# A recommendation tower with a factorised CIN: other unit marks for the gathers that are paced by TensorE

## The chip, the cores and the metric

The kernel runs on one core of one Trainium2 chip. Its time is the device time of one execution in microseconds; three executions were timed, and one more was profiled. Five engines work side by side: TensorE (PE) multiplies matrices, VectorE (DVE) and ScalarE (ACT) do elementwise work, GpSimd (POOL) here issues the indirect DMAs that gather table rows, SyncE (SP) issues plain DMAs. They wait for each other through semaphores only.

## The reference, cut to what matters

For each of 2048 samples 26 ids select 26 rows of 32 floats. A compressed interaction network (CIN) of two layers mixes the products of all pairs of fields, its outputs are summed over the 32 components, and an MLP of three layers gives one number.

```python
e = stack([tbl_f[ids[:, f]] for f in range(26)], axis=1)          # (2048, 26, 32)
x1 = einsum('bik,bjk,hij->bhk', e, e, W1) + b1
x2 = einsum('bik,bjk,hij->bhk', x1, e, W2) + b2
z = sum(concatenate([x1, x2], axis=1), axis=-1)                    # (2048, 256)
h = relu(concatenate([z, dense_ctx], axis=1) @ W_top1 + b_top1)
h = relu(h @ W_top2 + b_top2)
y = h @ W_top3                                                     # (2048, 1)
```

Ten of the tables have 1000 or 1250 rows, the other sixteen 1250 to 125000.

## The kernel before, in words

The batch is cut into 16 tiles of 128 samples. After a set-up, in which the weights are turned into moments of pairs, each tile goes through these steps.

- **Short tables.** The ten shortest tables lie on the chip in three bf16 parts. SyncE loads the ids of a tile, repeated over 125 partitions (`load_ids_all`, L307, 1250 rows of 512 bytes, called at L338 once DVE has read the ids before); DVE turns them into `ids_left` (L419) and one-hot masks (`make_onehot`, L424); PE multiplies masks with tables (`short_rows`, L862, in two parts per tile); DVE adds the three parts into `emb` (`make_rows`, L435).
- **Long tables.** The other sixteen fields are fetched by sixteen indirect DMAs of GpSimd, each 128 rows of 128 bytes (`gather`, L363). `emb` has two buffers, so tile t writes over tile t-2.
- **Pairs.** DVE transposes `emb` in two halves (L604), each when its gathers have landed, and multiplies all pairs of fields (L613 and thirteen L615 per half). ACT copies the diagonal blocks (L690). PE takes pairs times diagonals in sixteen *units* of eight matmuls (`t_units`, L825), and `t_full` counts the units of all tiles. ACT moves each unit out (L706).
- **CIN and MLP.** DVE packs the moments (L549 to L567), PE does the CIN (L839, L845), layer 1 for two tiles at once (L884) and layer 2 (L903).

On PE the row matmuls for tile t+1 stand inside tile t's units, ahead of units 3 and 9 counted from 0, that is behind the third and the ninth; in tile 0 behind the ninth and the thirteenth. Layer 1 stands behind the eighth unit of odd tiles. Layer 2 and the CIN of the tile before follow the sixteenth.

DVE works one tile ahead of PE. In its tile T it does: rows, transposes, pairs (the first half once PE has done unit 8 of tile T-1, the second once it has done unit 16), `ids_left` and masks for tile T+1, then remainders, packing of tile T-1 and parts of the MLP.

GpSimd issues the gathers of tile t in order, once DVE has transposed tile t-2. Ahead of some of them it waits for `t_full`, the units that PE has done. With `done` = 16 (t-2), the first eleven of a tile wait for these units of tile t-2: 1, 2, 3, 5, 6, 8, 9, 11, 12, 14, 15. The other five wait for nothing further. Tiles 0 and 1 are not paced this way. A gather completes by adding to `gathered[n][0]` or `[1]`, one for each half of the fields.

Of the kernel before, what the change touches and what calls it, by code (L numbers as in the profile page):

```python
# [62 lines left out]
UNITS = GROUPS // UNIT  # L63
# [47 lines left out]
PER_BANK = 5  # L111


PACED = 11


def short_fields(rows):
# [4 lines left out]
def build(nc, dense_ctx, ids, short_ids, tables, W_top1, b_top1, W_top2, b_top2, W_top3, W1, b1, W2, b2, out):  # L122
    ctx = ExitStack()
    with ctx:
# [3 lines left out]
        def sem(name):  # L128
            return ctx.enter_context(nc.semaphore(name))
# [123 lines left out]
        t_full, t_out = sem("t_full"), sem("t_out")  # L253
# [90 lines left out]
        @block.gpsimd  # L344
        def _(eng):
            eng.memset(ident[:, :], 0.0).then_inc(ident_zero, 1)
            eng.wait_ge(ident_zero, 1)
            eng.affine_select(out=ident[:, :], in_=ident[:, :], compare_op=ALU.not_equal, fill=1.0, base=0,
                              pattern=[[-1, NP]], channel_multiplier=1).then_inc(ident_ready, 1)

            for size, n in enumerate(CHUNKS):
                eng.iota(first_row_int[:, size:size + 1], pattern=[[0, 1]], base=0, channel_multiplier=n).then_inc(rows_known, 1)

            def gather(t, paced_by, marks):

                n = t % 2
                fields = [f for f in range(F) if f not in SHORT]
                for j, f in enumerate(fields):
                    mark = marks(j)
                    if mark > 0 and (j == 0 or mark > marks(j - 1)):  # L360
                        eng.wait_ge(paced_by, mark)
                        eng.nop(nofuse=True)
                    eng.indirect_dma_start(  # L363
                        emb[n][:, f * K:(f + 1) * K], None, tables[f],
                        bass.IndirectOffsetOnAxis(ap=idx[:, t * F + f:t * F + f + 1], axis=0),
                    ).then_inc(gathered[n][f // HF], 16)

            eng.wait_ge(idx_in, 16)
            eng.nop(nofuse=True)
            gather(0, prep_full, lambda j: 0)  # L370
            gather(1, prep_full, lambda j: AFTER_W2T + HF + 2 * j)
            for t in range(2, TILES):
                eng.wait_ge(embT_ready, 2 * (t - 1))
                gather(t, t_full, lambda j, done=UNITS * (t - 2): done + 1 + min(j, PACED) * UNITS // PACED if j < PACED else 0)

        @block.vector
        def _(eng):
# [382 lines left out]
        def _(eng):  # L760
# [20 lines left out]
            def make_v():  # L781

                eng.wait_ge(b1_in, 32)
                for n, (columns, _) in enumerate(v_jobs, AFTER_MOVED):
                    free_bank(n)
                    if n == AFTER_MOVED + JOBS_W1:
                        eng.wait_ge(extra_ready, 1)
                    if n == AFTER_V0:
                        eng.wait_ge(extra_ready, 2)
                    for a, (what, c, third, rows) in enumerate(columns):  # L790
                        dst = prep_bank(n)[0:rows, a * H:(a + 1) * H]
                        if what == "one":
                            last = nc.tensor.matmul(dst, w1p[:, c, 0:rows], ident[:, :], start=True, stop=True)  # L793
                        elif what == "cross":
                            last = nc.tensor.matmul(dst, w1s[c][:, HF + third, 0:rows], ident[:, :], start=True, stop=True)
                        else:
                            y_local = third + HF * (what == "other")
                            m = HF * c + third if what == "own" else HF * (1 - c) + third
                            nc.tensor.matmul(dst, w1p[:, c, 0:rows], w2T[:, m, :], start=True, stop=False)  # L799
                            pr = min(rows, NPAIR)  # L800
                            last = nc.tensor.matmul(prep_bank(n)[0:pr, a * H:(a + 1) * H], extra[c][:, y_local, 0:pr],  # L801
                                                    ident[:, :], start=False, stop=True)
                    last.then_inc(prep_full, 1)
# [160 lines left out]
```

## Time and profile before

| | us |
|---|---|
| three timed executions | 568.76, 571.32, 575.03 |
| their median | 571.32 |
| profiled execution, its time | 574.61 |
| profiled execution, its span | 572.6 |
| DMA traffic over the span | 20.05 MB, of it 4.21 MB by GpSimd's gathers |

The span runs from the first to the last instruction of the profiled execution, and the starts of rows are counted from its beginning. L363 is line 363 of the kernel. PE's instructions overlap, so its busy time is not its work at peak. An idle time stands in square brackets behind an instruction, with what ended it ("issue": nothing that the profile shows). Between two gathers of GpSimd that wait for nothing there are always some 0.30 us.

### The profile page before, as it was taken

How to read it: one execution, taken by the hardware profiler on the slowest of the kernel's cores; microseconds unless marked ns; L12 is line 12 of the kernel's file. 1: busy time of each engine (PE TensorE's matmuls, PEld its weight loads, DVE VectorE, ACT ScalarE, POOL GpSimd, SP SyncE). 2: the span in 40 equal slices, each digit the busy share in tenths (PEclk: the TensorE clock that was granted, in tenths of full speed). 3: DMA queues.
4: the chain of work that ended last, by engine and by line, in shares of the span. 5: the costliest groups of instructions: out<-in, count | busy, mean ns of one | idle time of the engine just before them, and what ended most of it. 6: DMA issues, size and time to landing. Idle time of an engine off the chain costs nothing.

```text
span 572.6 us, 13787 instructions
## 1 busy us (share of the span) xinstructions
PE 503.2 (88%) x5388; PEld 494.4 (86%) x5388; DVE 465.0 (81%) x1283; ACT 329.9 (58%) x524; POOL 379.7 (66%) x264
## 2 busy tenths in 40 slices
PE   2907789669997999999989999999899989999675
PEld 2706789669997999999989999999899989999675
DVE  4479991798978898989898999998999899975331
ACT  5801377738673756575657565666566656768001
POOL 6750294788787888787878888878787878500000
PEclk9956799779998999999999999999999999999978
DMA  7441112031413131313131314030304040000000
GB/s 212 93 99 36 42 21 40 7 41 21 45 20 43 24 43 22 46 20 45 22 44 22 41 20 48 15 50 13 50 14 50 12 50 15 11 2 1 0 1 1
DMA packets 31811, 20.05 MB, mean 35 GB/s; under 512 B 4968, under 2 KB 31213, under 8 KB 31648
## 3 DMA queue, kind: packets, MB, share of 16 engines
q0 software_dynamic: 8192, 4.21, 11.2%
q1 hardware_dynamic: 23584, 15.37, 10.7%
q8 instruction: 22, 0.36, 0.3%
q14 instruction: 13, 0.11, 0.1%
HBM read 19.56 MB, written 0.01 MB: 34 GB/s over the span
## 4 chain that ended last, share of the span: by engine, by line
PE 55%; DVE 25%; DMA 11%; issue 3%; SPq 2%; ACT 2%; POOL 1%; DVEq 0%; POOLq 0%; ACTq 0%
PE psum L825 22%; DVE work L615 11%; PE psum L845 11%; PE psum L862 9%; DMA emb<-in_tbl,idx 7%; DVE onehot L424 6%; DMA ids_all<-in_short_ids 4%; PE psum L884 4%; PE psum L903 3%; SPq L315 2%; PE psum L839 2%; PE psum L799 2%; PE psum L801 2%; DVE ids_left L419 1%; POOL emb L363 1%
## 5 line engine op out<-in xcount | busy, mean ns | idle before, releaser
L363 POOL DMA_INDIRECT emb<-in_tbl,idx x256 | 378.9, 1480 | 116.8 <-issue 65.9
L706 ACT COPY t_area<-psum 109x432 f32<-109x432 f32 x256 | 206.8, 935 | 77.3 <-PE psum L825 75.6
L825 PE MATMUL psum<-diag,work 128*109 128x108 f32 x2048 | 210.2, 262 | 4.8 <-DVE work L615 4.6
L825 PEld LDWEIGHTS psum<-diag,work 128*109 128x109 f32 x2048 | 204.4, 178 | 5.2 <-DVE work L615 4.8
L615 DVE TENSOR_TENSOR work<-embT 128x32 f32<-128x32 f32 (+12 forms) x416 | 129.3, 387 | 0.0
L862 PE MATMUL psum<-table_parts,onehot 125*128 125x96 bf16 x1440 | 71.5, 213 | 30.8 <-DVE onehot L424 30.7
L862 PEld LDWEIGHTS psum<-table_parts,onehot 125*128 125x128 bf16 x1440 | 68.9, 102 | 32.5 <-DVE onehot L424 32.5
L690 ACT COPY diag<-embT 32x416 f32<-32x416 f32 x128 | 70.3, 549 | 2.1 <-DVE embT L604 0.5
L845 PE MATMUL psum<-t_area,v 128*128 128x128 f32 x608 | 70.5, 275 | 0.0
L845 PEld LDWEIGHTS psum<-t_area,v 128*128 128x128 f32 x608 | 69.3, 192 | 0.0
L424 DVE TENSOR_SCALAR onehot<-ids_left 125x1280 bf16<-125x1280 bf16 (+1 forms) x160 | 60.9, 452 | 0.5
L713 ACT CAST z_hi<-psum 128x128 fp32r<-128x128 f32 x16 | 4.3, 266 | 84.9 <-PE psum L845 84.9
L845 PE MATMUL psum<-work,v 124*128 124x128 f32 x384 | 45.5, 275 | 0.0
L549 DVE COPY work<-t_area 28x1536 f32<-28x1536 f32 x32 | 32.4, 1014 | 15.1 <-PE psum L845 14.4
L845 PEld LDWEIGHTS psum<-work,v 124*128 124x128 f32 x384 | 44.2, 192 | 0.0
L677 ACT COPY v<-psum 64x128 f32<-64x128 f32 (+17 forms) x56 | 17.8, 342 | 40.9 <-PE psum L793 25.6
L604 DVE STREAM_TRANSPOSE embT<-emb 128x416 f32<-128x416 f32 x32 | 30.5, 981 | 13.3 <-DMA emb<-in_tbl,idx 11.4
L435 DVE TENSOR_REDUCE emb<-psum 128x96 f32<-128x288 f32 (+2 forms) x80 | 23.3, 349 | 21.7 <-PE psum L862 21.6
L567 DVE COPY t_area<-t_area 64x1664 f32<-64x1664 f32 (+2 forms) x48 | 28.8, 651 | 0.6
L561 DVE COPY work<-t_area 13x512 f32<-13x512 f32 (+1 forms) x64 | 26.7, 417 | 0.9
L799 PE MATMUL psum<-t_area 128*92 128x128 f32 (+13 forms) x104 | 21.8, 295 | 4.9 <-DVE onehot L517 3.3
L721 ACT ACTIVATE h_hi<-psum 128x512 fp32r<-128x512 f32 x16 | 9.8, 613 | 23.3 <-PE psum L884 20.8
(93 smaller groups left out, 468.9 us busy)
## 6 DMA issues: line engine op xcount, KB each, us to landing
ids_all<-in_short_ids SPq DMA_DIRECT2D x16, 625.0 KB
emb<-in_tbl,idx POOLq DMA_INDIRECT x256, 4.0
t_area<-in_L_rec_W SPq DMA_DIRECT2D x1, 1664.0 KB, 8.6
onehot<-in_tbl SPq DMA_DIRECT2D x5, 156.2 KB
t_area<-in_tbl SPq DMA_DIRECT2D x5, 125.0 KB
t_area<-in_W_top SPq DMA_DIRECT2D x1, 512.0 KB, 6.1
work<-in_W_top SPq DMA_DIRECT2D x1, 512.0 KB, 3.7
t_area<-in_L_rec_W SPq DMA_DIRECT2D x1, 338.0 KB, 3.2
```

Of the source, the lines that this page charges most:

```text
L363: eng.indirect_dma_start(emb[n][:, f * K:(f + 1) * K], None, tables[f], bass.IndirectOffsetOnAxis(ap=idx[:, t * F + f:t * F + f + 1], axis=0),
L424: last = nc.vector.tensor_scalar(onehot[:, ONEHOT_AT[c]:ONEHOT_AT[c + 1], :], ids_left[:, BY_CHUNK[c]:SHORTS, :], float(c), None, ALU.is_e ...
L549: nc.vector.tensor_copy(packs[first:first + UPPER, P28:P28 + N28, :], tsum[upper, n, other_at:other_at + N28, :])
L567: last = nc.vector.tensor_copy(tsum[LOW:2 * LOW, n, dst:dst + count, :], tsum[0:LOW, n, src:src + count, :])
L604: nc.vector.transpose(e[:, :, c * HF:(c + 1) * HF].rearrange("p g m -> p m g"), emb[n][:, c * HF * K:(c + 1) * HF * K].rearrange("p (m k) ...
L615: last = nc.vector.tensor_tensor(pairs[:, half, :, :, tri(r):tri(r) + r + 1], halves[:, g, :, 0:r + 1], halves[:, g, :, r:r + 1].broadcast ...
L690: last = nc.scalar.copy(diag[part, g, q, 0:F], embT[n][part, g, :])
L706: nc.scalar.copy(dst, src).then_inc(t_out, 1)
L799: nc.tensor.matmul(dst, w1p[:, c, 0:rows], w2T[:, m, :], start=True, stop=False)
L825: last = nc.tensor.matmul(dst[:, :, c * TS:(c + 1) * TS], pairs[:, half, g % HALF, c, :], diag[:, g, :, :], start=True, stop=True)
L845: last = nc.tensor.matmul(z_ps[:, NP:2 * NP], v[0:rows, s, :], src[0:rows, slot, :], start=(a == 0), stop=(a == len(terms) - 1))
L862: last = nc.tensor.matmul(rows_ps(t, part)[:, j * PARTS * K:(j + 1) * PARTS * K], onehot[:, ONEHOT_AT[c] + o - BY_CHUNK[c], :], table_part ...
```

## The change

The list of units for which the gathers of tiles 2 to 15 wait is written out. The first seven gathers wait for units 4, 6, 7, 10, 11, 13 and 14 of tile t-2, the eighth for unit 16. The eight behind it have the same mark as the eighth, so no wait is issued for them, but they stand behind it in the queue. A wait is issued with a nop where the mark is higher than that of the gather before, which makes eight waits a tile where there were eleven.

```diff
-PACED = 11
+MARKS = (4, 6, 7, 10, 11, 13, 14, 16)
+
+
+def mark_of(j):
+
+    return MARKS[min(j, len(MARKS) - 1)]
...
             for t in range(2, TILES):
                 eng.wait_ge(embT_ready, 2 * (t - 1))
-                gather(t, t_full, lambda j, done=UNITS * (t - 2): done + 1 + min(j, PACED) * UNITS // PACED if j < PACED else 0)
+                gather(t, t_full, lambda j, done=UNITS * (t - 2): done + mark_of(j))
```

## Rows read from the trace of the kernel before

**Rows 1.** The page: its first line and part 1, busy time by engine.
```profile
span 572.6 us, 13787 instructions
...
PE 503.2 (88%) x5388; PEld 494.4 (86%) x5388; DVE 465.0 (81%) x1283; ACT 329.9 (58%) x524; POOL 379.7 (66%) x264
```

**Rows 2.** The waits: who waited for whom, us in total, times, longest.
```profile
PE psum L862 <- DVE onehot L424: 30.7, 8, 14.3
...
DVE embT L604 <- DMA emb<-in_tbl,idx: 11.4, 9, 3.4
```

**Rows 3.** The chain that ended last, in order of time: start, us, what.
```profile
321.89 10.74 DMA emb<-in_tbl,idx
...
441.92 4.27 DMA emb<-in_tbl,idx
...
457.88 2.58 DVE onehot L424 x7
```

**Rows 4.** Timeline of PE, units and row matmuls: start, us, line, operation, idle before.
```profile
103.87 2.51 PE L825 MATMUL psum<-diag,work 128*109 128x108 f32 x24
...
302.59 5.58 PE L825 MATMUL psum<-diag,work 128*109 128x108 f32 x56
...
441.45 5.58 PE L825 MATMUL psum<-diag,work 128*109 128x108 f32 x56
...
460.51 2.21 PE L862 MATMUL psum<-table_parts,onehot 125*128 125x96 bf16 x48 [1.56 <-DVE onehot L424]
```

**Rows 5.** Timeline of DVE: first pair copies, transposes, ids_left.
```profile
106.71 0.27 DVE L613 COPY work<-embT 128x208 f32<-128x208 f32 x1
...
133.86 0.27 DVE L613 COPY work<-embT 128x208 f32<-128x208 f32 x1
...
306.32 0.37 DVE L613 COPY work<-embT 128x208 f32<-128x208 f32 x1
...
333.76 0.27 DVE L613 COPY work<-embT 128x208 f32<-128x208 f32 x1
...
362.14 0.27 DVE L613 COPY work<-embT 128x208 f32<-128x208 f32 x1
...
446.22 0.98 DVE L604 STREAM_TRANSPOSE embT<-emb 128x416 f32<-128x416 f32 x1 [1.65 <-DMA emb<-in_tbl,idx]
447.33 0.27 DVE L613 COPY work<-embT 128x208 f32<-128x208 f32 x1
...
455.60 1.01 DVE L419 TENSOR_SCALAR ids_left<-ids_all,first_row 125x640 bf16<-125x640 int32 x2
...
474.97 0.99 DVE L604 STREAM_TRANSPOSE embT<-emb 128x416 f32<-128x416 f32 x1 [0.64 <-DMA emb<-in_tbl,idx]
475.99 0.44 DVE L613 COPY work<-embT 128x208 f32<-128x208 f32 x1
```

**Rows 6.** Timeline of POOL, gathers of tile 14, numbers 4, 5, 14 and 15.
```profile
448.19 8.54 POOL L363 DMA_INDIRECT emb<-in_tbl,idx  x1 [0.31 <-issue]
457.04 1.04 POOL L363 DMA_INDIRECT emb<-in_tbl,idx  x1 [0.30 <-issue]
...
470.39 0.95 POOL L363 DMA_INDIRECT emb<-in_tbl,idx  x1 [0.30 <-issue]
471.64 0.95 POOL L363 DMA_INDIRECT emb<-in_tbl,idx  x1 [0.30 <-issue]
```

**Rows 7.** DMA queues from 456 to 474.5 us: packets, MB, share of 16 engines.
```profile
q0 software_dynamic: 384, 0.20, 20.2%
q1 hardware_dynamic: 1255, 0.64, 18.9%
```

**Rows 8.** Timeline of POOL: a gather of tile 2 that waits for PE.
```profile
105.62 0.95 POOL L363 DMA_INDIRECT emb<-in_tbl,idx  x1 [1.94 <-PE psum L825]
```

**Rows 9.** Timeline of POOL during the pairs of the tile that begins at 277.36.
```profile
278.29 1.03 POOL L363 DMA_INDIRECT emb<-in_tbl,idx  x1 [0.30 <-issue]
...
283.54 3.44 POOL L363 DMA_INDIRECT emb<-in_tbl,idx  x1 [0.30 <-issue]
```

## The prediction

> **What bounds the kernel now.** I read the page's first line and part 1, then the waits, then the chain in order of time, and last the timelines of GpSimd (POOL), VectorE (DVE) and TensorE (PE) side by side. PE is busy for 503 of 572.6 us, DVE for 465, POOL for 380 [rows 1]: near a bound, but not one engine's alone. The waits name what is lost: 30.7 us of PE for the one-hot masks of L424 (14.3 of it once, in the set-up), and 11.4 us of DVE's transposes for gathers [rows 2]. The chain joins them: gather, landing, transpose L604, pair products L615, L419, masks L424, and then the row matmuls L862 [rows 3]. So for every second tile the landing of its sixteen gathers sets the pace, and PE waits 1.56 us for what follows [rows 4]. In the other tiles PE's own queue sets it: the transposes wait 0.64 us at most.
>
> I measure by *turns*, from DVE's first pair copy L613 of one tile to that of the next. They start at 106.71, 133.86, 306.32, 333.76, 362.14, 447.33 and 475.99 [rows 5], among others: turns of 27.15, 27.44, 28.38 and 28.66 us. The transpose at 446.22, last of the turn that ends at 447.33, waited 1.65 us for a landing [rows 5]; without that wait a turn of 28.4 would be one of 26.8.
>
> **What holds the landing.** Two things. First, a gather costs POOL 0.95 us and 0.30 of gap, but one in each turn is stuck: 8.54 us from 448.19 [rows 6], ending at 456.73, 0.1 us after the second L419 (455.60 plus 1.01, [rows 5]). Whichever gather starts a little into L615 waits until L615 and L419 are over. From 457.04, nine gathers need 13.35 us (to 470.39), 1.48 each [rows 6], as DVE goes on with masks and packing. Second, L419 lets SyncE load the next ids_all. Its 1255 packets lie beside the gathers: hardware_dynamic carries 18.9% and software_dynamic 20.2% of the 16 DMA engines over 18.5 us [rows 7]. In the turn from 306.32 the last gather started at 321.89, yet the chain has it land 10.74 us later, at 332.6; from 447.33 it started at 471.64, 3.33 us before its transpose [rows 3, 5, 6]. Measured from the turn's start the last landing is at about 26.3 with the one, 27.6 with the other. When the gathers start matters much less than that they lie beside ids_all.
>
> Counting 16 records a tile back from the last gather, the stuck one is number (from 0) 11 of tile 2, 10 of tile 9, 8 of tile 10, 4 of tile 14. So 5, 6, 8 and 12 gathers, the stuck one included, end after L419 in the turns from 106.71, 306.32, 333.76 and 447.33.
>
> **The change, part by part.** It adds no instruction to speak of: eight waits with a nop in place of eleven. The gap ahead of a gather is 0.30 us with a wait that has long been met and without one, so three fewer are worth nothing. Behind a gather's wait on POOL's queue stand only later gathers; for them waits DVE's L604, and behind that pairs, masks and L862. SyncE's loads follow L419 and aren't moved past.
>
> *Where the new marks bind.* A gather of tile t waits for units of tile t-2. The first five wait for units 4, 6, 7, 10, 11 where 1, 2, 3, 5, 6 did; numbers 5 and 6 for 13 and 14 (before 8, 9); from 7 on all wait for unit 16. Mostly POOL is already later than that. Tile 14's number 4 starts at 448.19, its number 7 at 460.00 or later, and unit 16 of tile 12 ended at 447.03 (441.45+5.58) [rows 4, 6]. So in the late-running turns nothing moves: cost 0, hidden behind POOL's own lateness. Where POOL is early it binds. In tile 2 number 9 waits today for unit 14 of tile 0 and starts at 105.62, after 1.94 us idle [rows 8]. Units 14 to 16 take PE from 103.87 for 2.51 us [rows 4], so unit 14 ends at about 104.7, the gather starts 0.9 us behind, and unit 16 ends at 106.38. Number 7 then starts at about 107.3, half a microsecond into the pairs. It or number 8 is stuck instead of 11. Tile 9: ten are through before the stuck one; with unit 16 of tile 7 ending at 308.2 (302.59+5.58, [rows 4]) number 6 or 7 is stuck.
>
> *Price.* These two turns then look like that from 333.76, which has 8 gathers ending after L419 and takes 28.38 us: 28.4-27.15 = 1.2 and 28.4-27.44 = 1.0 us. The turns that have 8 to 12 already keep their length. POOL starts a few gathers later in its backlog, so it reaches its worst place (number 4 stuck, 28.66) a turn or two sooner: 0.3 us. Sum: +2.5 us. Bounds of each: the delay costs nothing below (a turn where PE's row matmuls come last anyway); above, the first costs 1.5 (28.66-27.15) and the second 1.2.
>
> The Trainium skill (SBUF — State Buffer, the box on engine ports) says that DVE instructions with two SBUF inputs or in a 2-port mode and GpSimd take one pair of ports as an exclusive lock, whole instructions long. The trace's stuck gather agrees (8.54 us). By that rule alone, nine gathers set free just as L615 begins would be the worst moment to choose.
>
> *Gathers that pass.* From 277.36 on, gathers ran at 1.03 us all through the first L615, and only the one at 283.54 was stuck, for 3.44 us [rows 9]. Nineteen gathers lie between that one and the stuck one before it; in common turns it is 15. So POOL falls behind by one a turn, and such a turn gives it back. It happened three times in 14. The change can shift which turns these are; I price that at 0 and keep it for the range.
>
> **Sum.** The profiled execution has a span of 572.6 us (its time 574.6); with +2.5, 577.1. It stands 3.3 above the median 571.3, so the forecast is 571.3+2.5 = 573.8.
>
> **Rivals.**
> 1. *No change at all* (571.3): POOL's lateness covers every mark, or PE covers the two turns. For it: the 12 us by which number 7 of tile 14 is behind its mark [rows 4, 6]. Against: DVE waits idle on landings, so what's late shows. Chance 0.2.
> 2. *Slower for good* (580): marks plus stuck gather throw POOL back so far that number 3 is stuck. Then a turn is 9.71 (447.33 to 457.04) + 13.35 + 2x1.25 + 3.33 + 1.02 (474.97 to 475.99) = 29.9, or 1.5 more than 28.4. In six of twelve turns +9, so 580.3. It decides once POOL no longer gets its passing turns. That is also what the rule in the skill makes likely. Against: a longer turn gives POOL more gathers, so it corrects itself. Chance 0.18.
> 3. *Faster*: a pause in POOL changes the phase, so that gathers pass L615 as at 277 in most turns, or the next tile's early gathers no longer lie beside ids_all and the last landing. If all six late turns lose their 1.65 us: 9.9, so 561.4; half of it, 566.4. It decides once the 11.4 us of DVE's waiting [rows 2] fall below about 6. Against: in the turn from 447.33 no gather of the next tile lay beside it until late, and it still took 28.66. Chance 0.14.
> The forecast has 0.48.
>
> **Range and chances.** The three runs before lie from 568.8 to 575.0. The range goes from 567.5 (forecast less this spread and part of rival 3) to 580.0 (rival 2 in half the turns). About 1% (5.7 us) is what a measurement of this kernel can tell from no change. Faster by over 1% is the greater part of rival 3, 0.13; slower by over 1% (over 577.0) is rival 2 with a tail of the forecast, 0.20; within 1%, 0.67.
>
> **What would show it.** Right: gather 7 of tile 2 starts at 107 or later; 8 or more gathers end after L419 in every turn; the first turn is 28.4; DVE's wait for landings rises from 11.4 to about 14. Wrong: turns with short stuck gathers (3 to 5 us) become common, or the first turn keeps 27.2 though its gathers come later (then PE's rows covered it), or turns of 29.9 appear.

## The result, and the profile after

| us | before | after |
|---|---|---|
| median of ten timed executions | 571.73 (565.86 to 576.21) | 580.28 (575.72 to 583.13) |
| profiled execution, span | 572.6 | 580.0 |

The ratio is 1.0189 (95% interval 1.0141 to 1.0237): slower by 8.6 us in the medians, by 7.4 us between the two profiled spans. The direction was forecast; the forecast size was 2.5 us, and 580.28 lies just above the range. A ratio is made only from the executions within 1.5% of a kernel's fastest one, so where a kernel scatters widely it differs from the ratio of the medians (here 1.015).

First the page of the changed kernel (first line, part 1) and its waits. Lines of the code have moved by five: L368 is the gather, L609 the transposes, L618 and L620 the pairs, L424 and L429 ids_left and masks, L830 the units, L867 the row matmuls.
```profile
span 580.0 us, 13745 instructions
...
PE 505.1 (87%) x5388; PEld 496.4 (86%) x5388; DVE 464.5 (80%) x1283; ACT 329.5 (57%) x524; POOL 365.8 (63%) x264
```
```profile
PE psum L867 <- DVE onehot L429: 33.8, 8, 13.5
...
POOL emb L368 <- PE psum L830: 30.3, 41, 5.4
...
DVE embT L609 <- DMA emb<-in_tbl,idx: 14.3, 8, 3.5
```
Against [rows 2], DVE's wait for landings rose from 11.4 to 14.3 us and PE's for masks from 30.7 to 33.8. GpSimd's wait for units is 30.3 us, the longest one 5.4. In the waits of the kernel before it was this:
```profile
POOL emb L363 <- PE psum L825: 19.2, 50, 1.9
```
The longest one is the place to look. The timeline of GpSimd, from the gathers of tile 9, numbers 2 to 6 (start, us, idle before):
```profile
300.26 0.94 POOL L368 DMA_INDIRECT emb<-in_tbl,idx  x1 [0.30 <-issue]
306.65 0.95 POOL L368 DMA_INDIRECT emb<-in_tbl,idx  x1 [5.45 <-PE psum L830]
307.90 0.94 POOL L368 DMA_INDIRECT emb<-in_tbl,idx  x1 [0.30 <-issue]
309.15 8.27 POOL L368 DMA_INDIRECT emb<-in_tbl,idx  x1 [0.30 <-PE psum L830]
317.73 1.05 POOL L368 DMA_INDIRECT emb<-in_tbl,idx  x1 [0.30 <-issue]
```
GpSimd was early here: in the turn from 277.88 all its gathers had passed the pairs. Then number 3 waited 5.45 us for unit 10, numbers 4 and 5 followed, and 5 was stuck until 317.42. Eleven gathers were left to end after ids_left. In the kernel before, at the same place, number 10 was stuck and six ended after ids_left. So the mark that bound here is unit 10 at number 3, and not unit 16 at number 7.

DVE's timeline shows the turns (the first pair copy starts one):
```profile
277.88 0.27 DVE L618 COPY work<-embT 128x208 f32<-128x208 f32 x1
...
308.02 0.27 DVE L618 COPY work<-embT 128x208 f32<-128x208 f32 x1
...
335.86 1.03 DVE L609 STREAM_TRANSPOSE embT<-emb 128x416 f32<-128x416 f32 x1 [2.13 <-DMA emb<-in_tbl,idx]
337.02 0.27 DVE L618 COPY work<-embT 128x208 f32<-128x208 f32 x1
```
The turn of tile 8 takes 29.00 us where it took 27.44 (306.32 to 333.76, [rows 5]), with 2.13 us of waiting for the landing. The turn of tile 7 takes 30.14 where it took 28.96 (277.36 to 306.32), and here it is not a gather. PE's timeline, and the stretches with the granted clock (columns: us, PE busy, PEld, DVE, ACT, POOL, clock, DMA share, GB/s):
```profile
291.47 3.52 PE L867 MATMUL psum<-table_parts,onehot 125*128 125x96 bf16 x48 [2.22 <-DVE onehot L429]
294.79 4.39 PE L830 MATMUL psum<-diag,work 128*109 128x108 f32 x40
```
```profile
292.20:295.60 3.40, 3.40 (x40) 3.40 (x39) 3.30 (x9) 0.00 (x0) 2.79 (x3) 0.52 0.41 36
295.60:299.00 3.40, 3.40 (x39) 3.40 (x37) 3.27 (x9) 2.86 (x4) 1.30 (x3) 1.00 0.40 53
350.20:353.60 3.40, 3.37 (x44) 3.37 (x45) 3.31 (x10) 0.00 (x0) 2.79 (x3) 0.51 0.39 44
...
190.00:500.00 310.00, 298.97 (x3382) 297.95 (x3381) 282.15 (x742) 195.26 (x290) 246.11 (x171) 0.98 0.23 30
```
PE takes up work again at 291.47, after 2.22 us of waiting for the masks. From 292.20 to 295.60 the granted clock was 0.52, which is the lower level (1.2 GHz) for nearly all of it, and in the next stretch 1.00. The 48 row matmuls took 3.52 us instead of the 2.21 of [rows 4]. The same happens behind the waits that end at 350.23 (2.08 us) and at 466.82 (2.80 us), but not behind the one that ends at 234.16 (2.04 us). In the kernel before the clock is whole from 190 to 500 us, though PE waited 2.04 us there too, until 290.76:
```profile
190.00:500.00 310.00, 302.24 (x3487) 301.39 (x3486) 289.16 (x757) 201.36 (x299) 255.19 (x172) 1.00 0.23 30
```

So the 7.3 us between the starts of the last turn (502.67 and 509.98) come from two kinds of turn. I add up the turns of tiles 1 to 14: the seven even ones are 3.2 us longer together (196.4 to 199.6), mostly by landings; the seven odd ones 4.5 us (199.6 to 204.1), of which those of tiles 7, 9 and 13, with the clock's fall, have 3.0 and that of tile 11, with a late landing, 1.2. The first turn starts 0.5 us sooner.

### The profile page after: what moved, and what is told of

Same layout as the page of the kernel before. It is cut to its first block, busy times and chain, and to the rows that moved or that the text cites. A ratio compares the mean times of both kernels' runs of the same rounds, so it can differ in the third digit from the quotient of the medians.

```text
span 580.0 us, 13745 instructions
## 1 busy us (share of the span) xinstructions
PE 505.1 (87%) x5388; PEld 496.4 (86%) x5388; DVE 464.5 (80%) x1283; ACT 329.5 (57%) x524; POOL 365.8 (63%) x264
## 3 DMA queue, kind: packets, MB, share of 16 engines
q1 hardware_dynamic: 23584, 15.37, 10.4%
q0 software_dynamic: 8192, 4.21, 10.4%
## 4 chain that ended last, share of the span: by engine, by line
PE 53%; DVE 23%; DMA 7%; POOL 7%; issue 5%; SPq 3%; ACT 2%; DVEq 0%; POOLq 0%; ACTq 0%
PE psum L830 20%; PE psum L850 11%; DVE work L620 10%; PE psum L867 8%; POOL emb L368 7%; DVE onehot L429 5%; PE psum L889 4%; DMA emb<-in_tbl,idx 4%; DMA ids_all<-in_short_ids 3%; PE psum L908 3%; SPq L320 2%; PE psum L844 2%; PE psum L804 2%; PE psum L806 2%; DVE ids_left L424 1%
## 5 line engine op out<-in xcount | busy, mean ns | idle before, releaser
L368 POOL DMA_INDIRECT emb<-in_tbl,idx x256 | 365.0, 1426 | 140.2 <-issue 78.1
L830 PE MATMUL psum<-diag,work 128*109 128x108 f32 x2048 | 209.6, 262 | 4.9 <-DVE work L620 4.7
L830 PEld LDWEIGHTS psum<-diag,work 128*109 128x109 f32 x2048 | 203.9, 178 | 5.2 <-DVE work L620 4.9
L620 DVE TENSOR_TENSOR work<-embT 128x32 f32<-128x32 f32 (+12 forms) x416 | 129.4, 388 | 0.0
L867 PE MATMUL psum<-table_parts,onehot 125*128 125x96 bf16 x1440 | 75.8, 219 | 33.9 <-DVE onehot L429 33.8
L867 PEld LDWEIGHTS psum<-table_parts,onehot 125*128 125x128 bf16 x1440 | 73.0, 106 | 35.7 <-DVE onehot L429 35.5
L429 DVE TENSOR_SCALAR onehot<-ids_left 125x1280 bf16<-125x1280 bf16 (+1 forms) x160 | 61.4, 455 | 0.5
L554 DVE COPY work<-t_area 28x1536 f32<-28x1536 f32 x32 | 31.9, 997 | 15.0 <-PE psum L850 14.3
L609 DVE STREAM_TRANSPOSE embT<-emb 128x416 f32<-128x416 f32 x32 | 30.4, 985 | 16.3 <-DMA emb<-in_tbl,idx 14.3
L572 DVE COPY t_area<-t_area 64x1664 f32<-64x1664 f32 (+2 forms) x48 | 28.2, 639 | 0.6
L566 DVE COPY work<-t_area 13x512 f32<-13x512 f32 (+1 forms) x64 | 26.6, 416 | 0.9
L587 DVE SCALAR_TENSOR_TENSOR h_lo<-psum,h_hi 128x512 fp32r<-128x512 f32 x16 | 11.1, 691 | 18.4 <-ACT h_hi L726 18.2
```

The source lines that it names most:

```text
L368: eng.indirect_dma_start(emb[n][:, f * K:(f + 1) * K], None, tables[f], bass.IndirectOffsetOnAxis(ap=idx[:, t * F + f:t * F + f + 1], axis=0),
L429: last = nc.vector.tensor_scalar(onehot[:, ONEHOT_AT[c]:ONEHOT_AT[c + 1], :], ids_left[:, BY_CHUNK[c]:SHORTS, :], float(c), None, ALU.is_e ...
L554: nc.vector.tensor_copy(packs[first:first + UPPER, P28:P28 + N28, :], tsum[upper, n, other_at:other_at + N28, :])
L572: last = nc.vector.tensor_copy(tsum[LOW:2 * LOW, n, dst:dst + count, :], tsum[0:LOW, n, src:src + count, :])
L609: nc.vector.transpose(e[:, :, c * HF:(c + 1) * HF].rearrange("p g m -> p m g"), emb[n][:, c * HF * K:(c + 1) * HF * K].rearrange("p (m k) ...
L620: last = nc.vector.tensor_tensor(pairs[:, half, :, :, tri(r):tri(r) + r + 1], halves[:, g, :, 0:r + 1], halves[:, g, :, r:r + 1].broadcast ...
```

## The experiments

Medians are of 6 to 12 executions each. A ratio is to the kernel before, which was timed again beside each group of kernels, with medians of 569.6 to 571.7. Differences to the changed kernel's 580.28 are therefore between groups.

**Which marks cost.** All of these change `MARKS` alone; a number past the end takes the last mark.

```diff
-MARKS = (4, 6, 7, 10, 11, 13, 14, 16)
+MARKS = (4, 6, 7, 7, 7, 8, 9, 11, 12, 14, 15, 15)
```


> Only the first three marks are the new ones (4, 6, 7); numbers 3 to 10 wait as in the kernel before, 11 to 15 for nothing. Theory A (the mark of unit 10 for gather number 3 stops GpSimd from working ahead across layer 1, so that number 5 is the stuck one in nearly every second turn): no more than 2 us above the kernel before, 571 to 574. Theory B (nine gathers behind the last unit): also 571 to 574. Theory C (the first marks matter, since every later gather queues behind them): 576 to 581.

573.74 us, ratio 1.0058 (1.0013 to 1.0104). The first three marks cost little.

```diff
+MARKS = (1, 2, 3, 10, 11, 13, 14, 14, 14, 14, 15, 15)
```


> Only numbers 3 to 6 have the new marks (units 10, 11, 13, 14); the first three wait for units 1, 2, 3, numbers 7 to 9 find unit 14 already met, 10 waits for 15, the rest for nothing. Theory A: most of the loss is here, 577 to 581, with number 5 stuck in the turns where layer 1 lies between units 8 and 9. Theory B: 571 to 574. Theory C: 571 to 574.

580.75 us in the median. Five of its six executions lie between 579.6 and 583.0 and one at 569.0, so there is no ratio to give; as far as it goes, theory A's 577 to 581.

```diff
+MARKS = (1, 2, 3, 5, 6, 8, 9, 16)
```


> Only the tail is new: numbers 0 to 6 wait as in the kernel before (units 1, 2, 3, 5, 6, 8, 9), number 7 and all behind it for unit 16. Theory A: 571 to 575, since with POOL late the mark of unit 16 has long been met. Theory B: 577 to 581, with 9 or more gathers after ids_left in every turn.

580.7 us, ratio 1.0198 (1.0137 to 1.0259). Theory A alone said 571 to 575 here, theory B alone said 571 to 574 for the middle marks. Both fell as they stood: each half costs about the whole, and together they don't cost twice.

```diff
+MARKS = (1,)
```


> Every gather of a tile waits only for unit 1 of the tile two before. Theory A: GpSimd can work further ahead than in the kernel before, so no slower than it, 566 to 573, with stuck numbers above 5. If instead the pacing protects something (gathers beside ids_all, or beside the row matmuls): 574 to 580.

569.65 us (the kernel before beside it: 570.57), ratio 0.9865 (0.9778 to 0.9952). Three of its seven executions lie at 561 to 563, the other four at 570 to 571. No pacing is needed; without it the kernel is no slower, and if anything a little ahead. Its waits:
```profile
DVE embT L609 <- DMA emb<-in_tbl,idx: 5.9, 5, 1.8
...
POOL emb L368 <- PE psum L830: 0.9, 3, 0.3
```

**The theory that took their place** (G): any mark that keeps GpSimd from having issued more than some seven gathers of a tile when DVE's pairs begin costs about the same, wherever it stands, and one that allows fewer costs more. Two sizes of the tail, with all other marks gone:

```diff
+MARKS = (1, 1, 1, 1, 1, 1, 1, 1, 1, 1, 16)
```


> Gathers 0 to 9 of a tile wait for unit 1 only, 10 to 15 for unit 16. Theory G (what costs is how little GpSimd may have issued when the pairs begin: a mark caps its lead, and a turn ends late with 8 or more gathers after ids_left): 6 to 8 gathers at least after ids_left, so near the kernel without marks, 569 to 573. If any wait for unit 16 cost, however many stand behind it: 577 to 581.

570.51 us, ratio 1.0016 (0.9976 to 1.0057).

```diff
+MARKS = (1, 1, 1, 1, 16)
```


> Gathers 0 to 3 wait for unit 1 only, 4 to 15 for unit 16. Theory G: 12 or more after ids_left in every turn, GpSimd's own issue becomes the bound, turns of 28.8 to 29.9: 584 to 592. If the loss saturates with nine gathers behind the last unit: 579 to 582.

586.91 us, ratio 1.0335 (1.0282 to 1.0387). Six, nine and twelve gathers behind the last unit: 570.5, 580.7, 586.9. The waits of the last one:
```profile
POOL emb L368 <- PE psum L830: 32.9, 12, 11.2
...
DVE embT L609 <- DMA emb<-in_tbl,idx: 21.7, 11, 3.5
```
And the smallest edit, one mark:

```diff
+MARKS = (1, 2, 3, 10, 10, 10, 10, 11, 12, 14, 15, 15)
```


> Marks of the kernel before, except that gather number 3 waits for unit 10 instead of 5 (and 4 to 6 stand behind it, their own marks already met); 7 to 10 wait for units 11, 12, 14, 15. Theory G (the lead that is allowed when the pairs begin): number 3 can start at earliest 1.6 us ahead of the pairs in every second turn, so number 5 is stuck there, and the time is that of the middle marks, 578 to 582. If the later marks are needed too: 571 to 575.

581.67 us, ratio 1.0265 (1.0199 to 1.0331). Moving gather number 3 from unit 5 to unit 10, with 4 to 6 behind it, costs by itself what the whole change costs. Three gathers of its tile 7, numbers 2 to 4, in GpSimd's timeline, the last of them stuck:
```profile
248.31 0.94 POOL L368 DMA_INDIRECT emb<-in_tbl,idx  x1 [0.30 <-issue]
249.55 0.94 POOL L368 DMA_INDIRECT emb<-in_tbl,idx  x1 [0.30 <-PE psum L830]
250.80 8.30 POOL L368 DMA_INDIRECT emb<-in_tbl,idx  x1 [0.30 <-issue]
```
I expected number 5 to be the stuck one. In the turns of tiles 3 to 7 it was number 4: the lead was lost in tile 2's turn and not won back for five tiles.

Turn lengths in us of four even tiles in each kernel's profile, with the gathers of the next tile that ended after ids_left, counted in each timeline:

| kernel | tile 6 | tile 8 | tile 10 | tile 12 |
|---|---|---|---|---|
| first three marks | 26.7 (6) | 26.4 (2) | 26.5 (4) | 26.7 (4) |
| tail of six | 28.3 (8) | 26.8 (6) | 28.6 (8) | 26.7 (2) |
| unit 1 only | 28.7 (8) | 26.9 (4) | 28.0 (7) | 28.4 (8) |
| before | 28.4 (11) | 27.4 (6) | 28.5 (9) | 28.5 (11) |
| middle marks | 28.6 (8) | 28.4 (8) | 28.4 (8) | 29.2 (11) |
| number 3 alone | 29.4 (12) | 29.0 (10) | 26.3 (5) | 28.9 (10) |
| tail of nine | 28.7 (9) | 29.2 (9) | 28.4 (9) | 28.9 (9) |
| after | 28.5 (11) | 29.0 (11) | 28.6 (11) | 28.8 (11) |
| tail of twelve | 28.9 (12) | 29.2 (12) | 29.7 (9) | 29.0 (12) |

With six or fewer left, an even turn is 26.3 to 27.4 us, near the 26.8 that the prediction gave as its floor; with eight or more it is 28.3 or longer, whichever marks brought the count about.

**Does ids_all hold the landing?** From tile 2 on it is loaded into 16 partitions only:

```diff
             def load_ids_all(t):
...
+                if not (isinstance(t, int) and t < 2):
+                    eng.dma_start(ids_all[0:16, :, :], src.broadcast_to([16, SHORTS, NP])).then_inc(ids_in, 16)
+                    return
```


> The changed kernel, but from tile 2 on each load of ids_all fills 16 partitions instead of 125 (160 rows of 512 bytes instead of 1250); the masks of the short tables are then wrong for most rows, the work on every engine is the same. Theory D (a late gather costs because it lies beside ids_all on the DMA engines): the last landing comes 3 to 4 us after its gather starts in every turn, every second turn falls to the 26.6 us that DVE and PE need, and the time falls to 560 to 567 although 9 or more gathers still follow ids_left. Theory E (GpSimd's issue itself is what is late): the time stays at 578 to 581.

571.06 us: 9.2 less than the changed kernel's 580.28, and between the two forecasts.

> The kernel before with the same short loads of ids_all. Theory D: 558 to 565, within 3 us of the changed kernel with the same loads, so that the marks cost little once ids_all is out of the way. Theory E: 569 to 573, still 8 below the changed one.

563.8 us: 5.8 less than the kernel before beside it (569.62). That is a difference of medians: the ratio is 1.0003 (0.9947 to 1.0058), set against the few executions of the kernel before near its fastest, which was a lone 558.8 in this group. So for the kernel before the gain rests on the medians, on the turns below and on the wide load further on. Theory D is half right. The load holds landings up; but with it out of the way the marks still cost 7 us, so its second number, "within 3 us", was wrong. The even turns of tiles 6 to 12 tell why, in both kernels with short loads: at 7 to 11 gathers after ids_left a turn is now 26.6 to 26.7 us, without a wait for a landing, but with 13 it is 28.9 to 29.1. There GpSimd's own issue comes last: in the changed kernel's turn of 29.06 us the last gather starts at 439.67, 2.3 us before the transpose that waited 2.20 us for it.

The two profiles without this edit hold such a case as well. In the turn of tile 14 there is no ids_all left to load. It has 9 gathers after ids_left in the kernel before and 11 in the changed one, and takes 26.7 and 27.2 us, with 0 and 0.55 us of waiting for a landing, where the other even turns with as many take 28.2 to 29.0.

**Bytes or descriptors?** The ids of a tile are laid out one behind the other, so that a row of 5120 bytes is read for each of 128 partitions. This is the kernel's own computation, with the same output.

```diff
-        ids_all = sb("ids_all", [CHUNK, SHORTS, NP], int32)
+        ids_all = sb("ids_all", [NP, SHORTS, NP], int32)
...
-                src = short_ids[:, bass.ts(t, NP)].rearrange("(o j) b -> o j b", o=1)
-                eng.dma_start(ids_all[:, :, :], src.broadcast_to([CHUNK, SHORTS, NP])).then_inc(ids_in, 16)
+                src = short_ids[t:t + 1, :]
+                eng.dma_start(ids_all[:, :, :].rearrange("p j b -> p (j b)"), src.broadcast_to([NP, SHORTS * NP])).then_inc(ids_in, 16)
...
-    inputs["short_ids"] = by_tile.transpose(2, 1, 0).reshape(SHORTS, B)
+    inputs["short_ids"] = by_tile.transpose(1, 2, 0).reshape(TILES, SHORTS * NP)
```


> The changed kernel with ids_all loaded as 128 rows of 5120 bytes instead of 1250 rows of 512 bytes (the ids of a tile laid out one behind the other, three more partitions filled). Same bytes, same result. If what delays a late gather is the number of descriptors beside it and not the bytes: as with the short loads, 567 to 573. If it is the bytes: 578 to 581.

569.9 us, ratio 0.9975 (0.9921 to 1.003), 10.4 less than the changed kernel.

> The same load of ids_all, and gathers that wait for unit 1 only. Descriptors: 558 to 564, ahead of both kernels, and close to the one before with the short loads (564). Bytes: 568 to 571, as without marks.

560.41 us, ratio 0.9852 (0.9797 to 0.9907).

> The kernel before with ids_all loaded as 128 rows of 5120 bytes. Theory G with the landing out of the way: only GpSimd's own issue is left, so between the two others with that load, 560 to 566.

560.17 us, ratio 0.9864 (0.9805 to 0.9923). The first line is the DMA queue's in 413 to 430 us of this last kernel, a stretch that begins with such a load, and then come DVE's transposes and first pair copies:
```profile
q1 hardware_dynamic: 144, 0.66, 10.8%
```
```profile
373.33 1.80 DVE L604 STREAM_TRANSPOSE embT<-emb 128x416 f32<-128x416 f32 x2
375.26 0.27 DVE L613 COPY work<-embT 128x208 f32<-128x208 f32 x1
...
401.63 1.78 DVE L604 STREAM_TRANSPOSE embT<-emb 128x416 f32<-128x416 f32 x2 [0.22 <-DVE emb L435]
403.54 0.27 DVE L613 COPY work<-embT 128x208 f32<-128x208 f32 x1
```
0.66 MB in 144 packets, against 1255 for 0.64 MB in [rows 7], and no wait for a landing at either tile, with 10 and 12 gathers after ids_left. (The next turn has 13, and there DVE waits 2.28 us.) As many bytes, and the effect is gone up to 12: it was the many small descriptors, each of them one row, and not the bytes. What about them does it isn't separated. The short way is that the wide load is over sooner: 134 of its 144 packets lie in the first 3.2 us, while of the 1255 only 990 have passed after 13.4 us, and the late gathers then have the engines to themselves. Both kernels with this load and loose marks beat the kernel before by 1.4 to 1.5%, and the two are alike, so the old marks cost nothing measurable. The changed marks still cost 9.7 us over the old ones (569.9 against 560.17).

**More partitions alone** made it worse. The only edit is that the rows of 512 bytes go to 128 partitions instead of 125.

> The changed kernel with ids_all loaded into 128 partitions instead of 125, still rows of 512 bytes (1280 of them). Loads of 1250 rows show 1255 packets, as if 5 engines carried them with one closing packet each. If it is the few engines that hold the last gather up: 1296 packets, the load done in 6 to 8 us instead of 16, and 568 to 572. If it is the number of descriptors: 577 to 581.

608.33 us, ratio 1.0709 (1.0648 to 1.077), and no expectation held. The DMA queue in 456 to 485 us, and PE's waits for nothing that the profile shows:
```profile
q1 hardware_dynamic: 1296, 0.66, 7.2%
```
```profile
PE psum L830 <- issue: 11.5, 3, 5.4
...
PE psum L867 <- issue: 6.2, 1, 6.2
```
1296 packets are 1280 and 16, where 1255 were 1250 and 5; that fits a load spread over 16 DMA engines instead of 5, which the profile doesn't name. It wasn't done sooner for it: after 17.4 us 1248 of the 1296 had passed. DVE waited 27.6 us for landings, and PE stood still 17.7 us in the midst of its own units and row matmuls. What PE lacked there stays open. That packets of a load on every engine hold up something PE needs is a guess.

**The clock.** Six matmuls of 480 columns keep PE busy ahead of its wait for masks, in the first part of the row matmuls of odd tiles from 3 on; they write to a bank that the row matmuls then fill. So that the bank is free, PE waits for the rows before (`rows_ready`) ahead of them and not behind the masks.

```diff
...
+            if warm:
+                eng.wait_ge(rows_ready, t)
+                for _ in range(6):
+                    nc.tensor.matmul(rows_ps(t, part)[0:PARTS * K, :], table_parts[:, 0].rearrange("p a k -> p (a k)"),
+                                     table_parts[:, 0:PER_BANK].rearrange("p c a k -> p (c a k)"), start=True, stop=True)
             eng.wait_ge(onehot_ready, t + 1)
...
```


> The changed kernel with six added matmuls of 480 columns ahead of PE's wait for the masks in every odd tile from 3 on, where PE idles about 2 us; their output is overwritten. Theory F (part of the loss is PE's clock falling to the lower level for 3.4 us after that idle time): no such fall between 200 and 500 us, and 3 to 5 us less, 575 to 578. Without it: 580 or, where the added work is not hidden, more.

578.66 us (574.24 to 581.9), 1.6 less than the changed kernel's median and just above theory F's 575 to 578. The ratio, 1.0285 (1.0235 to 1.0336), shows no gain over the changed kernel's 1.0189; it is set against the same lone fastest execution as above. The clock is whole in its profile:
```profile
200.00:500.00 300.00, 296.38 (x3404) 292.84 (x3403) 277.88 (x728) 191.79 (x284) 241.01 (x171) 1.00 0.25 31
```


> The kernel before with the same added matmuls. Its profile shows no fall of the clock between 200 and 500 us. Theory F: no gain, 570 to 573; a loss of up to 3 us if the matmuls are not hidden in the wait.

573.25 us (570.83 to 577.16), ratio 1.0208 (1.013 to 1.0285), 3.6 more than before in the medians; the added work isn't hidden there. If it costs as much in the changed kernel, the clock's falls were worth some 5 us; but 1.6 us of net gain lies within the scatter, so this is in keeping with theory F and doesn't show it.

## Why the prediction was wrong

**Right.** What bounds the kernel: landings set the even turns, PE's queue the odd ones, and a late gather comes back as PE's wait for masks. The wait for landings was forecast at about 14 us and is 14.3. Number 7 of tile 2 now starts behind unit 16, at 106.7. The sign was right. The three nops fewer were put at nothing, and no run sets them apart.

**Wrong: "in the late-running turns nothing moves: cost 0".** I read GpSimd's lateness off one execution and took it for a property of the kernel. It is a running balance. GpSimd loses about one gather in a common turn and wins back three to five in a turn where its gathers pass through the pairs. The kernel before keeps what it has won for several turns: 6, 8, 9, 10, 11, 12 gathers after ids_left in tiles 8 to 13. A mark that allows number 3 no sooner than 1.4 us ahead of the pairs takes it away at once: 11 in tile 8, after a turn with all gathers through. That is the term that I had at 0, a second time under "gathers that pass"; one mark of this kind costs 12 us by itself (581.67 against 569.6 beside it). The profile that I read it from had a time of 574.61, where ten timed executions run from 565.86 to 576.21: perhaps one with less lead to lose than most, which a single profile can't show.

**Wrong: the two priced turns.** The turn from 106.71 (27.15 us) was to grow by 1.2. It is 27.15 again (106.24 to 133.39), since there the gathers passed: three ended after ids_left, where the prediction had 8 or more in every turn. The turn from 306.32 was to grow by 1.0 and grew by 1.56; unit 16 was to leave number 6 or 7 stuck, but unit 10 at number 3 did more, and number 5 was. The yardstick for both was the turn from 333.76, an odd one whose transposes wait for no landing; so its 28.38 us isn't what a landing behind 8 gathers costs.

**Wrong: "when the gathers start matters much less than that they lie beside ids_all".** Beside it matters, as the short and the wide loads show (6 to 10 us). But in the table the count decides whether an even turn is 26.5 or 28.5, and the profile of before gave me a single even turn under seven to see that by.

**Missing: PE's clock.** Nothing in the prediction asked what a longer wait for masks does to PE's clock. Three falls in the changed kernel go with 3.0 of the 7.3 us between the two profiles. That they belong to the change, and not to the executions, isn't settled: between 200 and 500 us the kernel with the middle marks has three such falls, the one with a tail of nine has one, the one with one mark moved has one, and the one that waits for unit 1 only, the faster, has two.

**The rivals.** The slower one named the right place, a lead that marks take away, but its point of decision (number 3 stuck, 29.9 us) was not reached and wasn't needed: 8 or more after ids_left are enough. That its 580.3 is nearly the measured 580.28 is luck. It was six turns with 1.5 us more each; between the profiles the even turns have 3.2 us together, and the odd ones, which it left as they were, 4.5. A turn over 29.9 us did appear (tile 7, 30.14), but in it all gathers passed. The Trainium skill (SBUF — State Buffer, section "SBUF: two separate sides") describes the port pair that VectorE and GpSimd share as an exclusive lock, held for one whole instruction; a VectorE instruction with two SBUF inputs takes it only against a GpSimd instruction that reads SBUF, as a gather does for its ids. The stuck gathers (8.27, 8.30 us) agree with a lock in that they end with DVE's series, but they outlast more than 20 of its instructions and not one. Those that pass are not explained by it, and no run here took the pairs away.

## What to carry to other kernels

A queue that is always late looks indifferent to its marks in one profile; ask what it wins back in its good turns, and whether a mark lets it keep that. Before pacing transfers, look at what shares the DMA engines with them: here 1250 rows of 512 bytes cost 10 us that 128 rows of 5120 bytes don't, and that is more than any loosening of the marks gained. Test a list of marks in parts and in sizes, since two halves that each cost the whole point to a cap and not to a sum.

## What the runs showed of the hardware

A load of 1280 small descriptors whose packet count suggests 16 engines hurt far more than one of 1250 that suggests 5: 608 against 580 us, with PE idle for 17.7 us where it waited for nothing visible. Whether a gather is stuck goes with its start, counted from the first pair copy: over all kept profiles, tiles 1 to 14, none of 142 gathers that started less than 0.74 us in was stuck, each taking 0.94 to 1.05 us; of 149 that started 0.74 to 1.5 us in, 114 were, for about 8 us. Behind each of the other 35 the next one passed as well, and often all up to the second half of the pairs or beyond. What decides between them is open. Nor does the length of a wait decide whether PE's clock falls: it fell after a wait of 1.89 us (middle marks, until 294.44) and not after one of 3.08 us (tail of nine, until 351.92).
